# Two layer normalisations moved from VectorE to ScalarE activations, with the offset made by GpSimd

**Profiler page.** How to read it: one execution, slowest core, us unless ns; L and a number is a source line. 1 busy time by engine, 2 the same in 40 slices (tenths; PEclk the granted TensorE clock), 3 DMA queues, 4 the chain that set the end, 5 groups by cost and what they waited for, 6 DMA issues and landing times.

```text
span 364.6 us, 9388 instructions
## 1 busy us (share of the span) xinstructions
PE 316.6 (87%) x3086; PEld 255.6 (70%) x3086; DVE 270.8 (74%) x882; ACT 190.4 (52%) x578; POOL 150.8 (41%) x302
## 2 busy tenths in 40 slices
PE   4337799999999999999999999999999999998752
PEld 1326578777777777888777777777788877776541
DVE  2322577888888888888888888888888888887754
ACT  1004555555556556666555555665666655555421
POOL 6033344444444444444444444444444444432121
PEclk9999999999999999999999999999999999999975
DMA  6930111122111111121112222111211111222100
GB/s 131 219 119 10 27 22 24 35 38 37 36 23 33 32 35 33 36 36 35 35 33 38 38 36 36 19 33 34 36 35 35 35 36 34 37 36 37 24 14 30
DMA packets 61616, 15.06 MB, mean 41 GB/s; under 512 B 55552, under 2 KB 61184, under 8 KB 61440
## 3 DMA queue, kind: packets, MB, share of 16 engines
q1 hardware_dynamic: 61568, 14.46, 20.7%
HBM read 4.28 MB, written 4.19 MB: 23 GB/s over the span
## 4 chain that ended last, share of the span: by engine, by line
PE 37%; DVE 31%; POOL 13%; issue 9%; DMA 5%; SPq 3%; ACT 1%; DVEq 0%; POOLq 0%
PE ps_qk L768 15%; PE ps_p L736 13%; POOL rstd L348 9%; DVE xn L642 6%; DMA qkvb<-in_L_attn_b_qkv 4%; DVE stat L565 4%; DVE h L563 4%; PE ps_t L760 4%; POOL veps L346 3%; DVE stat L637 3%; DVE h L633 3%; DVE mv L557 3%; PE ps_s L782 2%; PE ps_o L811 2%; DVE ghit L624 2%
## 5 line engine op out<-in xcount | busy, mean ns | idle before, releaser
L346 POOL TENSOR_TENSOR veps<-mv,eps 128x1 f32<-128x1 f32 x64 | 13.2, 206 | 140.1 <-DVE mv L557 140.1
L768 PE MATMUL ps_qk<-xnT,wqkv 128*128 128x128 f32 x512 | 64.4, 280 | 1.7 <-ACT xnT L475 1.7
L768 PEld LDWEIGHTS ps_qk<-xnT,wqkv 128*128 128x128 f32 x512 | 61.5, 196 | 2.4 <-ACT xnT L475 2.2
L475 ACT COPY xnT<-ps_t 128x256 f32<-128x256 f32 x32 | 11.9, 373 | 92.7 <-PE ps_t L760 92.7
L782 PE MATMUL ps_s<-kdiag,qk 128*64 128x472 f32 x256 | 57.7, 572 | 2.3 <-DMA kdiag<-qk 2.3
L419 ACT ACTIVATE prob<-shifted 128x472 f32<-128x472 f32 x64 | 35.2, 597 | 38.3 <-DVE shifted L609 38.3
L442 ACT ACTIVATE qk<-ps_qk,qkvb 128x128 f32<-128x128 f32 x128 | 39.9, 368 | 6.4 <-PE ps_qk L768 6.4
L383 POOL TENSOR_TENSOR y<-y_raw,expb 128x256 f32<-128x256 f32 x32 | 23.3, 728 | 41.4 <-ACT y_raw L457 41.4
L760 PEld LDWEIGHTS ps_t<-ident,xn 128*128 128x128 f32 x64 | 6.8, 145 | 46.7 <-DVE xn L642 36.8
L609 DVE TENSOR_TENSOR shifted<-ps_s,top 128x472 f32<-128x472 f32 x64 | 38.3, 640 | 0.0
L348 POOL TENSOR_TENSOR rstd<-veps,half_exp 128x1 f32<-128x1 f32 x64 | 36.2, 566 | 5.0
(11 more groups left out here) (93 smaller groups left out, 691.6 us busy)
## 6 DMA issues: line engine op xcount, KB each, us to landing
kdiag<-qk SPq DMA_DIRECT2D x256, 14.8 KB, 1.9
out<-res SPq DMA_DIRECT2D x32, 128.0 KB, 2.0
vdiag<-v SPq DMA_DIRECT2D x64, 32.0 KB, 2.2
xT<-in_x SPq DMA_DIRECT2D x2, 960.0 KB, 12.2
wqkv<-in_L_attn_W_qkv SPq DMA_DIRECT2D x1, 768.0 KB, 13.9
wtok<-in_L_tok_W SPq DMA_DIRECT2D x1, 256.0 KB, 2.9
wout<-in_L_attn_W_out SPq DMA_DIRECT2D x1, 256.0 KB, 12.9
wffn<-in_L_ffn_w_expert SPq DMA_DIRECT2D x1, 256.0 KB, 12.5
```

Source lines behind the costliest of these rows:

```text
L768: last = nc.tensor.matmul(ps_qk[:, m, :], wqkv[:, c, P * m:P * m + P], xnT[u.par][:, c, :], start=(c == 0), stop=(c == KC - 1))
```

**Starting point.**

| what | before |
|---|---|
| median of 3 runs | 365.88 us (364.72 to 367.21) |
| the profiled execution, time / span | 366.34 us / 364.6 us |
| PE busy | 316.6 us (87%) |
| DVE busy | 270.8 us (74%) |
| ACT busy | 190.4 us (52%) |
| POOL busy | 150.8 us (41%) |
| chain that ended last | PE 37%, DVE 31%, POOL 13%, issue 9%, DMA 5% |

**Computes.**

```python
def _layernorm(x, axis=-1, eps=1e-05):
    m = jnp.mean(x, axis=axis, keepdims=True)
    v = jnp.var(x, axis=axis, keepdims=True)
    return (x - m) / jnp.sqrt(v + eps)

    h = _L0_tok_ref(x, L0_tok_W, L0_tok_b)
    h = h + _L0_attn_ref(_layernorm(h, axis=-1), L0_attn_W_qkv, L0_attn_b_qkv, L0_attn_W_out, L0_attn_b_out)
    h = h + _L0_ffn_ref(_layernorm(h, axis=-1), L0_ffn_w_gate, L0_ffn_w_expert, L0_ffn_b_expert)
    return h
```

**Patch.** Each normalisation becomes one ScalarE activation, Identity(scale * h + bias), with scale = rstd and bias = offset = -mean * rstd, which GpSimd computes in a third small operation. On ScalarE the first normalisation stands at the head of a step, before the copy of the transposed xn, and the second between the queries and the gate's exponential. The waits that guard reuse of h, h2, mv, rstd and offset are added.

```diff
@@ -145,6 +145,7 @@
         mv = [[sb(f"mv{l}_{j}", [P, 2]) for j in range(2)] for l in range(2)]
         veps = [[sb(f"veps{l}_{j}", [P, 1]) for j in range(2)] for l in range(2)]
         rstd = [[sb(f"rstd{l}_{j}", [P, 1]) for j in range(2)] for l in range(2)]
+        offset = [[sb(f"offset{l}_{j}", [P, 1]) for j in range(2)] for l in range(2)]
 
         resid = sb("resid", [P, PAIRS * HID])
 
@@ -250,6 +251,7 @@
 
         veps_ready = [sem(f"veps_ready{l}") for l in range(2)]
         rstd_ready = [sem(f"rstd_ready{l}") for l in range(2)]
+        offset_ready = [sem(f"offset_ready{l}") for l in range(2)]
         resid_ready = sem("resid_ready")
         y_ready = sem("y_ready")
         xnT_low_ready = sem("xnT_low_ready")
@@ -343,9 +345,12 @@
             def inverse_deviation(l, u):
 
                 after(pool, mv_ready[l], u)
+                after(pool, xn_ready if l == 0 else xn2_ready, u - 2)
                 nc.gpsimd.tensor_tensor(veps[l][u.par][:], mv[l][u.par][:, 1:2], eps[:], ALU.add).then_inc(veps_ready[l], 1)
                 after(pool, veps_ready[l], u)
                 nc.gpsimd.tensor_tensor(rstd[l][u.par][:], veps[l][u.par][:], half_exp[:], ALU.pow).then_inc(rstd_ready[l], 1)
+                after(pool, rstd_ready[l], u)
+                nc.gpsimd.tensor_scalar(offset[l][u.par][:], mv[l][u.par][:, 0:1], rstd[l][u.par][:], -1.0, ALU.mult, ALU.mult).then_inc(offset_ready[l], 1)
 
             def attention_residual(u):
 
@@ -406,6 +411,18 @@
             act.wait_ge(s_zeroed, 1)
             nc.scalar.activation(eps_exp[:], eps[:], ACT.Exp)
 
+            def normalize(u):
+                after(act, h_ready, u)
+                after(act, offset_ready[0], u)
+                after(act, xnT_done, u - 2)
+                nc.scalar.activation(xn[u.par][:], h[u.par][:], ACT.Identity, bias=offset[0][u.par][:], scale=rstd[0][u.par][:]).then_inc(xn_ready, 1)
+
+            def normalize2(u):
+                after(act, h2_ready, u)
+                after(act, offset_ready[1], u)
+                after(act, xn2T_done, u - 2)
+                nc.scalar.activation(xn2[u.par][:], h2[u.par][:], ACT.Identity, bias=offset[1][u.par][:], scale=rstd[1][u.par][:]).then_inc(xn2_ready, 1)
+
             def transposed_xn2(u):
                 after(act, xn2T_done, u)
                 after(act, ffn_done, u - 2)
@@ -480,6 +497,7 @@
                 if t.n == -1:
                     act.wait_ge(s_zeroed, 2)
                 if (t + 2).exists():
+                    normalize(t + 2)
                     transposed_xn(t + 2)
                 if (t - 2).exists():
                     expert(t - 2)
@@ -495,6 +513,8 @@
                     transposed_probs(t)
                 if (t + 2).exists():
                     queries(t + 2)
+                if (t - 1).exists():
+                    normalize2(t - 1)
                 if (t - 2).exists():
                     gate_sum(t - 2)
                 if (t + 1).exists():
@@ -554,20 +574,17 @@
 
             def aggregate(l, u):
 
+                after(dve, offset_ready[l], u - 2)
                 nc.vector.bn_aggr(mv[l][u.par][:], stat[l][u.par][:]).then_inc(mv_ready[l], 1)
 
             def residual(u):
                 after(dve, res_ready, u - 2)
+                after(dve, xn2_ready, u - 2)
                 after(dve, out_done, u)
                 after(dve, resid_ready, u)
                 nc.vector.tensor_tensor(h2[u.par][:], ps_p[:, 0:HID], resid[:, u.n * HID:(u.n + 1) * HID], ALU.add).then_inc(h2_ready, 1)
                 after(dve, h2_ready, u)
                 nc.vector.bn_stats(stat[1][u.par][:], h2[u.par][:]).then_inc(stat_ready[1], 1)
-
-            def normalize2(u):
-                after(dve, rstd_ready[1], u)
-                after(dve, xn2T_done, u - 2)
-                nc.vector.tensor_scalar(xn2[u.par][:], h2[u.par][:], mv[1][u.par][:, 0:1], rstd[1][u.par][:], ALU.subtract, ALU.mult).then_inc(xn2_ready, 1)
 
             def gate_value(u):
                 after(dve, gsum_ready, u)
@@ -630,16 +647,12 @@
             def tokens(u):
                 after(dve, tok_done, u)
                 after(dve, resid_ready, u - 2)
+                after(dve, xn_ready, u - 2)
                 nc.vector.tensor_tensor(h[u.par][:], ps_p[:, 0:HID], tokb[:], ALU.add).then_inc(h_ready, 1)
 
             def token_statistics(u):
                 after(dve, h_ready, u)
                 nc.vector.bn_stats(stat[0][u.par][:], h[u.par][:]).then_inc(stat_ready[0], 1)
-
-            def normalize(u):
-                after(dve, rstd_ready[0], u)
-                after(dve, xnT_done, u - 2)
-                nc.vector.tensor_scalar(xn[u.par][:], h[u.par][:], mv[0][u.par][:, 0:1], rstd[0][u.par][:], ALU.subtract, ALU.mult).then_inc(xn_ready, 1)
 
             def inverse_sums(u):
                 after(dve, pv_done, u)
@@ -653,8 +666,6 @@
                                         rsum[u.par][:].unsqueeze(3).to_broadcast([P, HP, 2, HD]), ALU.mult).then_inc(att_ready, 1)
 
             def step(t):
-                if (t + 2).exists():
-                    normalize(t + 2)
                 if (t - 1).exists():
                     inverse_sums(t - 1)
                 if (t - 3).exists():
@@ -678,8 +689,6 @@
                 if (t - 1).exists():
                     aggregate(1, t - 1)
                 filling = t.n < 0
-                if (t - 1).exists():
-                    normalize2(t - 1)
                 if (t + 3).exists():
                     tokens(t + 3)
                 if t.n == -2:
```

**Predicted.** It took the chain of waits ending TensorE's 0.46 us gap as the bound, at most 15 us to win; savings of 0.15 and 0.08 make 0.23 us x 32 = 7.5 us, thus 358.4 us; predicted 358.5, range 353 to 367 us.

**After the run.** The edit cost 6.6% of the run time.

| | before | changed |
|---|---|---|
| median, 4 runs each | 365.3 us (364.1 to 367.21) | 389.66 us (385.7 to 390.94) |
| ratio, 95% interval | | 1.066 (1.062 to 1.070) |
| span of the profiled execution | 364.6 us | 389.1 us |
| PE / DVE busy | 316.6 / 270.8 us | 325.0 / 237.6 us |
| ACT / POOL busy | 190.4 / 150.8 us | 229.0 / 169.7 us |

The changed kernel is 24.4 us slower. VectorE lost 33 us of work and ScalarE took up 39 us, and neither became the engine that is always busy: TensorE waits more, 17.7 us of 200 against 9.3 us (200 less the last row).

The account below looks back on a forecast made before the run.

Parts of the forecast that it names:

- The loop as what bounds the kernel, and TensorE's gap of 0.46 us as the most there is to win: TensorE's gap before the first xn's transposes, ended by the chain of waits; closing it wholly would save 15 us.
- The second normalisation leaves VectorE, but the gate's reciprocal waits for the exponential, which stands behind it on ScalarE: 0.15 us saved: From the second power to VectorE's gate: gate was to start near 193.0 instead of 193.18 us, 0.15 us a pair saved.
- In the first normalisation the offset adds 0.27 us and an activation of 0.45 takes the place of VectorE's 0.80: 0.08 us saved: At the first normalisation: offset plus 0.27 us, activation 0.45 in place of VectorE's 0.80, 0.08 us a pair saved.
- The activation at 0.45 us, between 0.37 and 0.60: ScalarE's normalising activation, estimated at 0.45 us, between 0.37 for 128 elements and 0.60 for 472.
- TensorE finds the second normalisation's result (xn2) in time: At the transposes of xn2: input there at 192.7 us, about when TensorE reaches them, so nothing lost.
- Nothing added elsewhere in the loop: The sum held only two savings, 0.15 and 0.08 us a pair; no cost elsewhere in the loop was counted.
- The strongest way to the other side: Offset and activation each 0.15 us dearer, in series twice, and xn2 late: 0.35 us a pair against the sum, 370 us.
- ScalarE's load, the rival reason: Rival posed with the experiments: ScalarE carries too much, so its copies come late; no chance given.

**Why the prediction was wrong.**

The prediction was 358.5 us (353 to 367), 2% faster; the kernel took 389.66 us. The main cause: GpSimd's third operation, the offset (-mean times inverse deviation), was put between the power and the normalisation, twice in the one loop that paces the kernel. That operation alone, added to the kernel before with both normalisations left on VectorE, took the time from 364.65 to 386.51 us; left out of the changed kernel, it gave 357.0 us, with both activations still on ScalarE.

The loop, once round for each pair of signals, is: VectorE adds the residual (h2) and makes the second normalisation's mean and variance; GpSimd makes the power; the second normalisation and the gate's exponential and reciprocal follow; VectorE makes the first normalisation's mean and variance; GpSimd makes its power; the first normalisation, TensorE's transposes of its result xn, and TensorE's products up to the next h2. The prediction had the path right and mis-sized its terms: it put the loop at 0.23 us shorter, and it measured 0.63 us longer (10.49 us against 9.86). Over 32 pairs these 0.86 us are 27 of the 31 us by which it was off; most of the rest was lost while the pipeline filled, where the first h2 came 4.6 us later than before.

- *The loop as what bounds the kernel, and TensorE's gap of 0.46 us as the most there is to win*: right, as a bound. Without the offset TensorE had no gap between 100 and 300 us and the kernel ran at 357.0 us, 7 us less than before, of the 15 us that the bound allowed.
- *The second normalisation leaves VectorE, but the gate's reciprocal waits for the exponential, which stands behind it on ScalarE: 0.15 us saved*: the mechanism was seen and mis-sized. From the end of the second power to the start of the first normalisation's mean and variance it measured 1.42 us against 1.35 before, 0.07 us lost. The offset starts 0.10 us after the power and takes 0.27 us (priced 0.21 with a handover of 0.07); the activation takes 0.60 us, not 0.45; from the exponential's start to the reciprocal are 0.38 us, not 0.3. What the prediction missed is that order is the lever here: with the exponential ahead of the second activation and nothing else changed the time fell from 389.66 to 371.63 us.
- *In the first normalisation the offset adds 0.27 us and an activation of 0.45 takes the place of VectorE's 0.80: 0.08 us saved*: this is the step that failed most. From the end of the first power to TensorE's transposes it measured 1.34 us against 0.89, 0.45 us lost. A gap of 0.10, the offset 0.51, a handover of 0.08, the activation 0.60 and 0.05 to TensorE make 1.34. The offset takes 0.51 us where it runs beside VectorE's `res`, the operation of 128x256 that makes the output from two large tiles in SBUF, and 0.27 us where it doesn't overlap.
- *The activation at 0.45 us, between 0.37 and 0.60*: it was taken from a length of 128 elements out of PSUM with one operand per partition and one of 472 elements without any. The activation here has two, bias and scale, and at 256 elements takes as long as the exponential over 472 (0.60 us). The Trainium skill, "ScalarE: Activation LUTs", section "What ACT_TABLE_LOAD costs", gives 186 ns plus 0.833 ns an element with immediates and about 93 ns more for each operand per partition. For this one that is an estimate of 0.585 us by that page, and the trace's 0.600 us agrees.
- *TensorE finds the second normalisation's result (xn2) in time*: wrong. A new gap of 0.33 us a pair opened before its transposes; it is there with the exponential moved ahead as well (6.7 us over 20 pairs) and with the second normalisation alone on ScalarE (6.6 over 20), so this delay is the second normalisation's own.
- *Nothing added elsewhere in the loop*: 0.10 us a pair came in between TensorE's transposes and the next h2. The change put a fourth wait ahead of h2 on VectorE, long fulfilled when VectorE comes to it. With the three waits that it had added to VectorE's queue gone, the idle time before h2 fell from 0.23 to 0.12 us a pair and the kernel took 386.09 us.
- *The strongest way to the other side*: offset and activation each 0.15 us dearer, twice, and xn2 late, 370 us. It named the right mechanism and came out 20 us short. It counted 0.35 us a pair, though 0.15 us for each of four operations in series is 0.60, which would have given about 378 us; measured, the loop was 0.86 us a pair worse than the sum that this stands on (+0.63 against -0.23; 0.23 x 32 is 7.4 us, written as 7.5).

ScalarE's load, the rival reason, is ruled out: without the offset it stays 228.1 us busy and the kernel is faster than before, and with the offset added to the kernel before it is 190.1 us busy, as before, and the kernel is 21.9 us slower. Moving one normalisation alone cost 7.8 us (the second, 371.8 us) or 13.6 us (the first, 377.69 us) over 364.05 us. Their sum, 21.4 us, is a little below the 24.4 us of both together.

**What to carry to other kernels.**

Price a moved operation from the last input that it waits for to the first that waits for it: here VectorE was relieved by 33 us and the kernel got slower (the same move without the offset was worth 7 us), while a [128, 1] operation of 0.27 us cost some 22 us over 32 pairs, because it stood in series twice. If algebra needs a new small operand (here the bias), look at whether it is ready before the slowest other input; here it needed the power, which was the slowest. When an operation moves into another engine's queue, look at what stands behind it there: with two neighbouring instructions of ScalarE swapped, 18 us of the 24 came back.

**What the runs showed of the hardware.**

- GpSimd's `tensor_scalar` on [128, 1] took 0.264 to 0.267 us in the kernels where nothing large overlapped it, and in the changed kernel 0.51 us (196.85 to 197.36 us) beside VectorE's three-operand `res` (196.91 to 197.30). With the first normalisation alone on ScalarE the two overlapped for 0.22 us instead of 0.39 in the pair looked at, and the offset took 0.36 us. The Trainium skill, "GPSIMD Engine Reference", section "Specifications", says that GpSimd's way to SBUF is shared with VectorE and contended by instructions with two SBUF inputs; the trace agrees. No run took the overlap away and left all else in place, so the cause is argued from where the two times occur. `res` itself took 0.39 us there, and 0.77 us in the kernel without the offset, where it ran beside GpSimd's `resid` (128x256, two inputs).
- A wait that was long fulfilled was not free here. VectorE's idle time before h2 was 0.23 us in the changed kernel, with the added wait on `xn2_ready`, and 0.12 us without it, and in the two kernels with one normalisation moved it was 4.5 us over 20 pairs where `xn2_ready` is waited for and 2.7 us where it isn't.
- VectorE's same `tensor_scalar` over 128x256 took 0.41 us for the second normalisation and 0.80 us for the first, which ran beside GpSimd's `resid` (0.73 us, begun 0.06 us earlier); that this is the reason is argued, not tested. ScalarE's activation took 0.60 us in both places (599 and 600 ns).
